# Attention loop: out-projection and its additions in two halves, and ScalarE's exponential ahead of the projection's high part

## The edit

Each group's out-projection is done in two halves of two tiles in two successive steps: the even group's in tiles 3 and 4, the odd group's in tiles 0 and 1 of the next unit (before: whole in tile 3 and whole in tile 2). Each half has its own two fills of the ring with two 128-column products each, and its own four additions. ScalarE takes the exponential of the step's first head ahead of the projection's high part. VectorE's remainder of a projection is written at the head of the next step, which leaves it behind the same additions and ahead of the same copy as before. The loop has two steps more at its end.

```diff
     def outed(self, s):
-        for q in ((s - LAG - 8) // 4, (s - LAG - 11) // 4):
-            if 0 <= q < self.n // 4 and s == 4 * q + LAG + (11 if q % 2 and q < self.n // 4 - 1 else 8):
-                return q
+
+        for half in range(2):
+            for late in (8, 9):
+                q = (s - LAG - late - half) // 4
+                if 0 <= q < self.n // 4 and s == 4 * q + LAG + late + half and late == 8 + q % 2:
+                    return q, half
         return None
 
     def steps(self):
-        return range(self.n + LAG + 5)
+        return range(self.n + LAG + 7)
...
             # count_ring
-            if (q := self.outed(s)) is not None:
+            if o := self.outed(s):
                 for h in range(2):
-                    add(("out", q, h), "dve", 4)
+                    add(("out", *o, h), "dve", 2)
...
-        def out(q):
+        def out(q, half):
             p = q // 2 // BATCH
             wait(pe, self.o_copied, q + 1)
-            if q % 4 == 0:
+            if q % 4 == 0 and half == 0:
                 wait(pe, self.w_o_loaded[p % 2], 16 * (p // 2 + 1))
-            rs = [self.fill["out", q, h] for h in range(2)]
-            for k in range(4):
+            rs = [self.fill["out", q, half, h] for h in range(2)]
+            for k in range(2 * half, 2 * half + 2):
                 for h in range(2):
-                    if k == 0:
+                    if k == 2 * half:
                         self.wait_emptied(pe, rs[h] - 3)
...
-                    if k == 3:
+                    if k == 2 * half + 1:
                         mm.then_inc(self.filled, 1)
...
             # ScalarE
+            if s < n:
+                exp(s, 0)
             if pj := self.projected(s):
                 project(*pj)
-            if s < n:
-                exp(s, 0)
...
-        def add(q):
+        def add(q, half):
...
-            wait(dve, self.exped, 8 * (q + 1))
-            nc.vector.reciprocal(self.recip[:, q % 2, :, :], self.row_sum[:, :, i:i + 4]).then_inc(self.recip_done, 1)
-            wait(dve, self.recip_done, q + 1)
-            done = [self.emptied[self.fill["out", q, h]][1] for h in range(2)]
+            if half == 0:
+                wait(dve, self.exped, 8 * (q + 1))
+                nc.vector.reciprocal(self.recip[:, q % 2, :, :], self.row_sum[:, :, i:i + 4])\
+                    .then_inc(self.recip_done, 1)
+                wait(dve, self.recip_done, q + 1)
+            done = [self.emptied[self.fill["out", q, half, h]][1] for h in range(2)]
...
-                r = self.fill["out", q, h]
+                r = self.fill["out", q, half, h]
                 wait(dve, self.filled, r + 1)
-                for k in range(4):
+                for k in range(2 * half, 2 * half + 2):
                     x = core.x[:, b * QT + 4 * g + k, :]
                     if h:
-                        wait(dve, self.dve_moved, done[0] - 3 + k)
+                        wait(dve, self.dve_moved, done[0] - 1 + k % 2)
...
             # VectorE
         for s in self.steps():
+            if s >= 1 and (pj := self.projected(s - 1)):
+                project(*pj)
             turns = self.chunks(s - LAG)
...
-            if (q := self.outed(s)) is not None:
-                add(q)
-            if pj := self.projected(s):
-                project(*pj)
+            if o := self.outed(s):
+                add(*o)
```

More of the change, by code:

```diff
@@ L363, in sync @@
             self.load(sp, p)
-            sp.wait_ge(self.filled, self.fill["out", 2 * BATCH * (p - 2) + 3, 1] + 1)
+            sp.wait_ge(self.filled, self.fill["out", 2 * BATCH * (p - 2) + 3, 1, 1] + 1)
             self.load_out(sp, p)
@@ L491, in tensor @@
                 turn(e, 1)
-            if (q := self.outed(s)) is not None:
-                out(q)
+            if o := self.outed(s):
+                out(*o)
             if pj := self.projected(s):
@@ L544, in scalar @@
                 if q >= 2:
-                    wait(act, self.filled, self.fill["out", q - 2, 1] + 1)
+                    wait(act, self.filled, self.fill["out", q - 2, 1, 1] + 1)
                 nc.scalar.activation(self.o_sb[q % 2][:], core.O[:], ACT.Copy).then_inc(self.o_copied, 1)
@@ L584, in move @@
                 .then_inc(self.dve_moved, 1)
-        def add(q):
+        def add(q, half):
             u, g = q // 2, q % 2
             b, i = u % BATCH, 4 * (q % 8)
-            wait(dve, self.exped, 8 * (q + 1))
-            nc.vector.reciprocal(self.recip[:, q % 2, :, :], self.row_sum[:, :, i:i + 4]).then_inc(self.recip_done, 1)
-            wait(dve, self.recip_done, q + 1)
-            done = [self.emptied[self.fill["out", q, h]][1] for h in range(2)]
+            if half == 0:
[4 more added lines that the diff above has]
+            done = [self.emptied[self.fill["out", q, half, h]][1] for h in range(2)]
             if q >= 4:
-                wait(dve, self.dve_moved, self.emptied[self.fill["out", q - 4, 1]][1])
+                wait(dve, self.dve_moved, self.emptied[self.fill["out", q - 4, half, 1]][1])
             for h in range(2):
-                r = self.fill["out", q, h]
+                r = self.fill["out", q, half, h]
                 wait(dve, self.filled, r + 1)
-                for k in range(4):
+                for k in range(2 * half, 2 * half + 2):
                     x = core.x[:, b * QT + 4 * g + k, :]
                     if h:
-                        wait(dve, self.dve_moved, done[0] - 3 + k)
+                        wait(dve, self.dve_moved, done[0] - 1 + k % 2)
                     nc.vector.scalar_tensor_tensor(
```

## What the kernel has to compute

```python
x = x + _L0_attn_ref(_layernorm(x), W_qkv, W_out)      # 32 query heads, 16 k/v heads, causal, ALiBi
x = x + _L0_ffn_ref(_layernorm(x), w_gate, w_up, w_down)
x = x + _L1_attn_ref(_layernorm(x), Wq, Wk, Wv, Wo, bo)  # 16 heads, causal
x = x + _L1_ffn_ref(_layernorm(x), gate_w, w1, b1, w2, b2)

# both attention blocks, per batch and head
scores = jnp.einsum('bhqd,bhkd->bhqk', q, k) / math.sqrt(HEAD_DIM)
scores = scores + bias[None]                        # ALiBi, first block alone
scores = jnp.where(causal[None, None], scores, -jnp.inf)
attn = jax.nn.softmax(scores, axis=-1)
out = jnp.einsum('bhqk,bhkd->bhqd', attn, v)
out = out.transpose(0, 2, 1, 3).reshape(B, S, Q_DIM)
return out @ W_out
```

## Baseline

| | |
|---|---|
| time, median of 3 runs | 1735.46 us (1732.98 to 1736.77) |
| the profiled execution, its own time | 1735.17 us |
| span of the profile | 1733.3 us |
| mean granted TensorE clock | 0.973 |
| TensorE busy | 1524.6 us, 88% |
| TensorE weight load busy | 978.3 us, 56% |
| VectorE busy | 1257.3 us, 73% |
| ScalarE busy | 1094.6 us, 63% |
| GpSimd busy | 50.2 us, 3% |

### Its profile

The page is one execution under the profiler, slowest core; times in us unless marked ns, Lnnn a source line. Parts: engine busy times, 40 slices in busy tenths (PEclk is TensorE's granted clock), DMA queues, the critical chain, the costliest instruction groups (busy, mean ns, idle before and its releaser), DMA issues. The chain is left out here.

```text
span 1733.3 us, 39123 instructions
## 1 busy us (share of the span) xinstructions
PE 1524.6 (88%) x15230; PEld 978.3 (56%) x15230; DVE 1257.3 (73%) x3391; ACT 1094.6 (63%) x2610; POOL 50.2 (3%) x100
## 2 busy tenths in 40 slices
PE   5899999999999999999999996968999999999983
PEld 4555555555556555555555554555555555555552
DVE  5677777777777777777777775356777777777763
ACT  4667667666676666676666764346676676666652
POOL 2000000000000000000000000010000000000000
PEclk9999999999999999999999999888999999999995
DMA  1000000000000000000000000000000000000000
GB/s 45 5 2 6 6 2 6 6 2 6 6 2 6 6 1 6 6 1 6 6 1 6 3 2 15 0 22 4 1 6 6 1 6 6 2 6 3 2 1 25
DMA packets 19435, 11.00 MB, mean 6 GB/s; under 512 B 7849, under 2 KB 18994, under 8 KB 19250
## 3 DMA queue, kind: packets, MB, share of 16 engines
q1 hardware_dynamic: 19250, 8.47, 1.8%
HBM read 7.41 MB, written 1.05 MB: 5 GB/s over the span
## 5 line engine op out<-in xcount | busy, mean ns | idle before, releaser
L514 ACT ACTIVATE a_prob<-a_prob,a_neg_max 128x128 f32<-128x128 f32 (+7 forms) x768 | 591.2, 770 | 158.7 <-DVE a_neg_max L571 158.6
L571 DVE CUSTOM_DVE_ANT_0 a_prob<-scores,a_rel 128x128 f32<-128x128 f32 (+7 forms) x768 | 549.9, 754 | 154.8 <-PE scores L428 129.2
L459 PE MATMUL O<-a_PT,a_V 128*64 128x512 f32 (+3 forms) x2304 | 455.3, 503 | 0.0
L444 PE MATMUL TP<-ident,a_prob 64*128 64x64 f32 x4610 | 366.0, 231 | 34.4 <-DVE x L602 20.3
L444 PEld LDWEIGHTS TP<-ident,a_prob 64*128 64x128 f32 x4610 | 280.8, 138 | 197.2 <-issue 87.8
L428 PE MATMUL scores<-a_Kh,a_Qh 64*128 64x512 f32 (+3 forms) x1152 | 286.7, 392 | 57.0 <-DVE a_neg_max L571 53.9
L582 DVE COPY a_PT<-TP 128x512 f32<-128x512 f32 (+3 forms) x385 | 212.4, 555 | 51.9 <-PE TP L444 48.0
L523 ACT ACTIVATE a_PT<-TP 128x384 f32<-128x384 f32 (+3 forms) x382 | 186.1, 487 | 98.9 <-PE TP L444 52.8
L444 PE MATMUL PJ<-ident,a_prob 64*128 64x64 f32 x2302 | 234.7, 231 | 15.6 <-DVE x L602 9.5
L428 PE MATMUL scores<-a_Kl,a_Qh 64*128 64x512 f32 (+3 forms) x1152 | 243.9, 351 | 0.0
L444 PEld LDWEIGHTS PJ<-ident,a_prob 64*128 64x128 f32 x2302 | 180.2, 138 | 98.7 <-issue 42.9
(11 more groups left out here) (146 smaller groups left out, 1416.7 us busy)
## 6 DMA issues: line engine op xcount, KB each, us to landing
x<-L_attn_inputs SPq DMA_DIRECT2D x4, 256.0 KB, 4.0
a_raw<-L_attn_W_qkv SPq DMA_DIRECT2D x16, 64.0 KB, 1.9
a_raw<-L_attn_W_qkv SPq DMA_DIRECT2D x32, 32.0 KB, 2.0
a_w_o<-L_attn_W_out SPq DMA_DIRECT2D x16, 64.0 KB, 1.8
out<-x SPq DMA_DIRECT2D x1, 1024.0 KB, 6.2
a_wv<-L_attn_W_qkv SPq DMA_DIRECT2D x1, 512.0 KB, 5.5
a_wv<-L_attn_Wv SPq DMA_DIRECT2D x1, 512.0 KB, 4.4
a_raw<-L_attn_Wq SPq DMA_DIRECT2D x8, 64.0 KB, 2.0
```

The source lines that it names most:

```text
L444: mm = nc.tensor.transpose(self.bank(rs[half])[:, col:col + D], self.prob[h][e % 4][rows, k * P:(k + 1) * P], core.ident[rows, rows])
L459: mm = nc.tensor.matmul(core.O[h * D:(h + 1) * D, lo:512], self.V[:, b * QT + k, j * D:(j + 1) * D], self.PT[g][:, h, k, lo:512], start=(k ...
L514: nc.scalar.activation(p[:, 0:nk], p[:, 0:nk], ACT.Exp, bias=self.neg_max[:, h, e % 4:e % 4 + 1], scale=-1.0, accum_out=self.row_sum[:, h, ...
L571: nc.vector.tensor_tensor_reduce(out=self.prob[h][s % 4][:, 0:nk], in0=core.S[h][:, col:col + nk], in1=self.rel[:, SEQ - nk:SEQ], scale=-s ...
```

## Forecast, written ahead of the run

TensorE, busy for 88% of the span, was taken as the bound. Removed waits of 33 and 19 us, 52 us at most, less 15 and about 10 us returned, left 26 us: 1709 us, range 1688 to 1732.

## Measured

The edit cost 4.9% of the run time.

The changed kernel takes 1820.13 us (median of 4, 1817.36 to 1822.08) against 1735.9 us before, a ratio of 1.0487 with a 95% interval of 1.0468 to 1.0506: 84 us slower. Forecast were 1709 us, within 1688 to 1732 us.

The account below looks back on a forecast made before the run.

Parts of the forecast that it names:

- The waits of transposes for additions: Around tile 2, TensorE's next transposes wait for VectorE's last addition; removing this saves 33 us at most.
- The out-projection's waits for ScalarE's copy: In tile 2's step the out-projection waits some 0.4 us for ScalarE's copy; removing this saves 19 us at most.
- the halves in tiles 0 and 1: Out-projections in tiles 0 and 1 may wait for ScalarE's copies as in tile 2, returning another 10 us or so.
- The strongest way to a slower kernel: Tiles 4, 0, 1: each half stalls TensorE as much as tile 2 does now; about 1760 us; slower 0.13.
- the real swap: On ScalarE, the exponential no longer queues behind the projection's high part; no separate size given.
- The half in tile 4: Next transposes wait for tile 4's additions, an estimated 0.3 us, 15 us in all given back.

## Review

### Why the prediction was wrong

The main cause of the 84 us: the odd group's half out-projections now stand in tiles 0 and 1, directly behind the turn of a second chunk, and need the very bank that this turn has just filled. TensorE stops there for ScalarE's copy, 0.66 us in tile 0, right after its two stops for VectorE's maxima (0.48 and 0.59 us), and in two units of three the granted clock then falls to half for 3.4 us or more. With the odd group put back whole into tile 2 and the even group left in halves the kernel took 1733.6 us, 0.9986 of before (0.9975 to 0.9998). With everything changed, but the values product moved ahead of the half in tiles 0 and 1, it took 1736.3 us.

The loss in parts, by the spans of the profiles (1733.3 and 1820.2 us): 48.8 us in the attention loops are the clock, since three unused matmuls in the gap of tile 0 took them away and left every tile's full-clock time as it was; 28.7 us in the loops are there at the full clock too, 0.61 us per unit, of which 0.51 us went when ScalarE's copy in tile 0 was taken ahead of the exponential; 9.4 us are outside these loops. Of those, 7.2 us are the steps behind the first block's last tile, with its last out-projections: 30.1 us at a granted clock of 0.72 against 22.9 us at 1.00 before, and 24.0 us at 1.00 in the run with the gap of tile 0 filled, which has the same code there. So most of these 7.2 us are the clock again. The rest is a sum of small differences that no run isolates.

Point by point:

- The waits of transposes for additions were to go, 33 us at most. Right in mechanism: in the trace those waits were 29.8 us and are gone; tile 2 fell from 5.77 to 3.22 us. This gain was real, and was more than eaten by the two tiles that took the work over: tile 0 rose from 3.42 to 5.07 us and tile 1 from 3.39 to 4.63 us, at the full clock.
- The out-projection's waits for ScalarE's copy, 19 us, were to go, and the halves in tiles 0 and 1 to return about 10 us of it. This is the term that was mis-sized. They rose from 19.0 to 44.3 us over the whole run. The wait belongs to a place, not to tile 2: an out-projection pays it wherever it follows a second chunk's turn. The change replaced one such place per unit by two, and in tile 0 the copy stands behind the longest exponential (1024 columns, 1.14 us). With ScalarE's copy taken ahead of that exponential, the sum of the tiles at the full clock fell from 32.40 to 31.89 us (31.79 before).
- The strongest way to a slower kernel was to be a stall of TensorE at the additions of the halves in tiles 4, 0 and 1, with 1760 us. Wrong mechanism: TensorE's waits for additions are 1.2 us in the attention blocks of the whole run. Without the clock's part the time is near that number (1767 us with the gap of tile 0 filled), but by the copy.
- The clock was not in the forecast at all. That is the step that failed most: all waits were added up as if each cost its own length. In the kernel before, no unit but the first of each block has any half clock, with two stops in a row around tile 0; the trace gave no price for a third one, and the change put it there. Filling the third stop with unused matmuls brought the kernel from 1820.1 to 1767.3 us, so the clock alone was worth 53 us. With the copy ahead of the exponential the third stop was shorter and the clock still fell, 89 us at half, 1780.3 us. The Trainium skill, "TensorE: Matmul & The Clock Gate", section "A second HAM failure mode: psum-queue depth-cycling", tells of a TensorE that idles briefly between groups of matmuls while it cycles through PSUM banks, so often that its clock swings between the two levels. The trace agrees: no wait of TensorE between 400 and 1000 us is longer than 0.7 us, and the clock swings once in two units of three. The kernel before cycles through the same banks, and its clock does not swing behind the first units.
- ScalarE's exponential ahead of the projection's high part was called the real swap. It moved no tile: with that order alone and the out-projections whole, the tiles sum to 31.81 us against 31.79. The kernel took 1.0046 of before (1.0028 to 1.0064), with the difference outside the attention loops and at a lower clock there, which stays open. The order does not bring these 7.5 us by itself: with the same order and the even group in halves the kernel took 1733.6 us.
- The half in tile 4 was to cost 0.3 us, by transposes that wait for its additions. Tile 4 rose by 0.49 us and tile 3 fell by 0.57 us when only the even group was halved: about even. Those waits did not come. With the odd group moved as well, the half in tile 3 waits 0.25 us for VectorE's remainder of a projection (10.8 us in the whole run), and tile 3 takes 4.98 instead of 4.64 us: a wait that the forecast did not have.

### What to carry to other kernels

Before moving work into a lighter step, look at what stands directly ahead of it on its own engine: a fill that reuses a bank filled a moment ago waits out the copy's latency however light the step is, and one that has an unrelated product in front of it does not. On TensorE count stops in a row as well as their lengths, and look at the granted clock in stretches of a few us where several meet; a mean of 0.96 was 49 us here. If a gap can't be closed, an unused matmul in it is a cheap test of whether the clock is what is being paid.

### What the runs showed of the hardware

- The granted clock fell for 3.4 or 6.8 us at a time in loops where no wait of TensorE between 400 and 1000 us was over 0.7 us: with two stops around tile 0 (0.48 and 0.59 us) it stayed at 1.00, with a third of 0.66 us behind them it fell in 30 of 46 units, and with that third one cut to 0.14 us of idle time still in 26 of 46. With unrelated work in the third one's place it stayed at 1.00.
- Three matmuls of 512 columns in a gap of 0.66 us added nothing to the tile's 5.07 us and saved 53 us of the kernel's time.
- At half clock the projection's products took 0.63 instead of 0.39 us and the values product 1.55 instead of 0.87 us; tile 0 took 6.7 instead of 5.07 us.
